# Asking for the norm rows first, building their tables behind four LN chunks, and moving one cast batch past wv's load

**Trace summary.** The page is one execution under the profiler, slowest core; times in us unless marked ns, Lnnn a source line. Parts: engine busy times, 40 slices in busy tenths (PEclk is TensorE's granted clock), DMA queues, the critical chain, the costliest instruction groups (busy, mean ns, idle before and its releaser), DMA issues.

```text
span 2968.7 us, 43605 instructions; the slowest of 8 cores (2956.6 to 2968.7 us)
## 1 busy us (share of the span) xinstructions
PE 2788.3 (94%) x15104; PEld 1356.5 (46%) x15104; DVE 997.0 (34%) x2470; ACT 759.7 (26%) x1640; POOL 226.5 (8%) x369
## 2 busy tenths in 40 slices
PE   4879978888888999999999999999999999999999
PEld 2434434554555444444444444444444444444444
DVE  4544567676662444333000333000333000333000
ACT  3433337776778111211000111000111000111000
POOL 0011124443420000000000000000000000000000
PEclk9989989999999999999999999999999999999999
DMA  8697967788756333545555545555545555545563
GB/s 185 126 146 112 116 87 93 108 114 101 108 114 122 128 142 128 197 151 169 179 182 180 168 151 168 180 180 182 167 152 167 181 186 180 163 153 166 182 192 99
DMA packets 109841, 445.47 MB, mean 150 GB/s; under 512 B 13632, under 2 KB 13888, under 8 KB 101440
## 3 DMA queue, kind: packets, MB, share of 16 engines
q1 hardware_dynamic: 89856, 335.58, 34.9%
q0 software_dynamic: 9984, 90.19, 22.7%
q10 hardware_dynamic: 9792, 16.91, 1.6%
HBM read 499.25 MB, written 100.66 MB: 202 GB/s over the span
## 4 chain that ended last, share of the span: by engine, by line
PE 81%; ACT 5%; DMA 5%; DVE 4%; issue 3%; DVEq 1%; POOL 1%; ACTq 0%; POOLq 0%; SPq 0%
PE b L1131 30%; PE b L1103 30%; PE b L1056 8%; PE b L909 4%; ACT pt L841 3%; PE b L1009 3%; PE b L1028 2%; DMA xa<-x 2%; DMA wv<-wvp 2%; PE b L946 2%; PE b L935 1%; DMA kwb<-kwr 1%; DVE bn L523 1%; ACT sqj L820 1%; PE b L895 1%
## 5 line engine op out<-in xcount | busy, mean ns | idle before, releaser
L1131 PE MATMUL b<-wr,act 128*128 128x512 bf16 x4096 | 884.7, 379 | 0.0
L1103 PE MATMUL b<-qT,wr 128*128 128x512 bf16 x4032 | 870.9, 379 | 0.0
L1131 PEld LDWEIGHTS b<-wr,act 128*128 128x128 bf16 x4096 | 400.8, 98 | 483.3
L1103 PEld LDWEIGHTS b<-qT,wr 128*128 128x128 bf16 x4032 | 394.5, 98 | 475.5
L858 ACT ACTIVATE act<-t 128x512 bf16<-128x512 f32 x256 | 161.3, 630 | 1382.7 <-DVE t L730 1382.7
L841 ACT ACTIVATE pt<-b,nb 128x512 bf16<-128x512 f32 (+3 forms) x640 | 370.0, 621 | 106.0 <-PE b L1009 98.8
L725 DVE TENSOR_SCALAR t<-b 128x512 f32<-128x512 f32 x256 | 177.0, 691 | 555.2 <-PE b L1103 555.2
L747 DVE TENSOR_TENSOR xr<-b,xr 128x512 f32<-128x512 f32 x64 | 44.3, 691 | 837.7 <-PE b L1131 837.7
L1009 PE MATMUL b<-qT,kT 128*128 128x512 bf16 (+3 forms) x640 | 222.1, 350 | 37.9 <-ACT pt L841 25.2
L909 PE MATMUL b<-wq,ln1T 128*128 128x512 bf16 x1024 | 241.2, 390 | 14.3 <-ACT latT L811 14.3
L1028 PE MATMUL b<-v,pt 128*128 128x129 bf16 x2176 | 226.4, 221 | 10.0 <-DVE pt L681 6.6
(11 more groups left out here) (120 smaller groups left out, 1460.6 us busy)
## 6 DMA issues: line engine op xcount, KB each, us to landing
wr<-w2b SPq DMA_DIRECT2D x256, 512.0 KB, 3.8
wr<-w1b SPq DMA_DIRECT2D x252, 512.0 KB, 3.4
w1b<-w1p POOLq DMA_DIRECT2D x64, 512.0 KB, 30.9
w2b<-w2p POOLq DMA_DIRECT2D x64, 512.0 KB, 22.7
xa<-x SPq DMA_DIRECT2D x16, 1024.0 KB, 14.6
xd<-x SPq DMA_DIRECT2D x16, 1024.0 KB, 5.3
x2s<-xd SPq DMA_DIRECT2D x16, 1024.0 KB, 3.9
xr<-x2s SPq DMA_DIRECT2D x64, 256.0 KB, 4.0
```

The source lines that it names most:

```text
L1103: mm = t.matmul(bank[4 * (tb % 2) + fc % 4], wt[:, dc * 128:(dc + 1) * 128], qT[:, dc, tb * 512:(tb + 1) * 512], start=(dc == 0), stop=(dc ...
L1131: return t.matmul(bank[b0 + tcl], act[:, col, tcl * 128:(tcl + 1) * 128], wt[:, fs * 512:(fs + 1) * 512], start=(fc == 0), stop=(fc == 63))
```

**Old kernel.**

| what | value |
|---|---|
| runs | 2971.22, 2974.76, 3123.16 us (median 2974.76) |
| profiled execution | 2970.2 us, span of its slowest core 2968.7 us |
| spans of the 8 cores | 2956.6 to 2968.7 us |
| TensorE matmul busy | 2788.3 us (94%) |
| VectorE, ScalarE, GpSimd busy | 997.0, 759.7, 226.5 us |
| chain that ended last | PE 81%, ACT 5%, DMA 5%, DVE 4%, issue 3% |
| DMA in it | xa<-x 2%, wv<-wvp 2%, kwb<-kwr 1% |

**Computes.**

```python
h = layernorm(x)
q = rope(rmsnorm(h @ wq, q_norm_w))                 # wq 2048 x 2048, rope on 64 of 128
latent = h @ w_kv_down                              # 2048 x 512
k = rmsnorm(concat(rope(latent @ w_k_rope), latent @ w_k_nope), k_norm_w)
v = latent @ wv                                     # wv 512 x 2048
x = x + softmax(causal(q @ k.T / sqrt(128))) @ v @ wo
a = gelu(clip(round(layernorm(x) @ W1.T / 0.1)) * 0.1)   # W1 8192 x 2048
x = x + a @ W2.T
```

**Modification.** The two rows are asked for first, `qwb` on SyncE's queue ahead of x and `kwb` on ScalarE's ahead of the two columns. On VectorE the first four chunks of LN come ahead of the tables, and the bound moves into the loop over Q: VectorE's part to the end of tile 32, ScalarE's root to the start of tile 33, the bias to the end of tile 34. The rows and their results get another place in SBUF, which the keys use later. On GpSimd, two cast batches at 41 and 51 tiles of Q become one at 53, behind wv's load; the batches between attention's steps become eleven, one every 43 steps in place of one every 46.

```diff
-    qwb = sb("qwb", [128], F32, R2 + 12288)
-    kwb = sb("kwb", [128], F32, R2 + 12800)
-    qkm = sb("qkm", [2], F32, R2 + 13312)
-    bnd = sb("bnd", [1], F32, R2 + 13344)
+    qwb = sb("qwb", [128], F32, Z + 7168)
+    kwb = sb("kwb", [128], F32, Z + 7680)
+    qkm = sb("qkm", [2], F32, Z + 8192)
+    bnd = sb("bnd", [1], F32, Z + 8224)
...
         def sync_prog(sy):
+            sy.dma_start(out=qwb, in_=bass.AP(qwr_h.tensor, 0, [[0, 128], [1, 128]])
+                         ).then_inc(d_sm, 16)
             sy.dma_start(out=xa[0], in_=x_h[0:128, :]).then_inc(d_xa[0], 16)
...
             g.wait_ge(s_Q, 34)
             cast_batch(3)
-            g.wait_ge(s_Q, 41)
-            cast_batch(4)
             g.wait_ge(s_Q, QEND[2] + 1)
             load_cast(wv, wv_h, d_wv)
-            g.wait_ge(s_Q, 51)
-            cast_batch(5)
+            g.wait_ge(s_Q, 53)
+            cast_batch(4)
             g.wait_ge(s_Q, 57)
...
                 key_part(it)
-                if it % 46 == 20 and 6 + it // 46 < 16:
-                    cast_batch(6 + it // 46)
+                if it % 43 == 20 and 5 + it // 43 < 16:
+                    cast_batch(5 + it // 43)
...
             stats(0)
             stats(1)
             factors(0)
+            stats(2)
+            factors(1)
+            ln_copy(0)
+            stats(3)
+            factors(2)
+            ln_copy(1)
+            factors(3)
+            ln_copy(2)
+            ln_copy(3)
 
             v.wait_ge(s_sin, 2)
...
-            v.drain()
-            v.tensor_tensor(qwb, qwb, qwb, OP.mult)
...
-            v.tensor_scalar(nb, nb, 0.0, None, OP.min).then_inc(s_nb, 1)
-            stats(2)
-            factors(1)
-            ln_copy(0)
...
+            def bound_squared():
+
+                v.tensor_tensor(qwb, qwb, qwb, OP.mult)
+                v.tensor_tensor(kwb, kwb, kwb, OP.mult)
+                v.drain()
+                v.tensor_reduce(qkm[:, 0:1], qwb, axis=AX, op=OP.max)
+                v.tensor_reduce(qkm[:, 1:2], kwb, axis=AX, op=OP.max)
+                v.drain()
+                v.tensor_tensor(bnd, qkm[:, 0:1], qkm[:, 1:2], OP.mult).then_inc(s_bnd, 1)
+
+            def exp_bias():
+                v.wait_ge(s_bsq, 1)
+                v.tensor_scalar(nb, nb, -1.0, EXP_ROOM, OP.mult, OP.add)
+                v.drain()
+                v.tensor_scalar(nb, nb, 0.0, None, OP.min).then_inc(s_nb, 1)
...
                     ln_copy(LN_TR[n])
+                if n == 32:
+                    bound_squared()
+                if n == 34:
+                    exp_bias()
...
         def scalar_prog(s):
+            s.dma_start(out=kwb, in_=bass.AP(kwr_h.tensor, 0, [[0, 128], [1, 128]])
+                        ).then_inc(d_sm, 16)
             s.dma_start(out=qwc, in_=qw_h).then_inc(d_sm, 16)
             s.dma_start(out=kwc, in_=kw_h).then_inc(d_sm, 16)
-            s.dma_start(out=qwb, in_=bass.AP(qwr_h.tensor, 0, [[0, 128], [1, 128]])
-                        ).then_inc(d_sm, 16)
-            s.dma_start(out=kwb, in_=bass.AP(kwr_h.tensor, 0, [[0, 128], [1, 128]])
-                        ).then_inc(d_sm, 16)
...
             apply(0)
-            s.wait_ge(s_bnd, 1)
-            s.activation(nb, bnd, AF.Sqrt, scale=128.0).then_inc(s_bsq, 1)
             root(2)
...
             for n in range(64):
+                if n == 33:
+                    s.wait_ge(s_bnd, 1)
+                    s.activation(nb, bnd, AF.Sqrt, scale=128.0).then_inc(s_bsq, 1)
```

**Forecast.** The prediction took TensorE to bound the kernel, though standing still where the change acts. Terms of -12, -5, +1 and 0 were summed to -16 from 2974.8, giving 2958 us, range 2947 to 2970.

**Outcome.** About level: a run takes 0.34% less time than it did.

The time is 2963.07 us, median of 14 runs (2957.45 to 3337.24), against 2974.26 us (2968.94 to 3367.02) for the kernel before, run beside it. The ratio is 0.9966 with a 95% interval of 0.9956 to 0.9975: 0.34% of 2974 us, about 10 us. The profiled execution took 2960.19 us, its slowest core 2958.6 us (before 2968.7).

What follows compares the result with a forecast made beforehand.

Steps and rivals of the forecast that it cites:

- wv: End of Q: with one cast batch fewer ahead, wv's load lands before TensorE asks, removing 10.87 us idle and slow matmuls: -12 us.
- the start: Start-up: without kwb's wait, x's fifth chunk can be asked for up to 12 us sooner, of which 5 count: -5 us.
- eleventh batch: Attention: one more cast batch between its steps takes 3.86 us of GpSimd, delaying the keys' norms; about 1 us shows: +1.
- the moved bound: Q's loop: the bound on the exponent, moved there, fits into VectorE's idle time: 0 us.
- kept 5 of the 12 us: Start-up: fourth chunk waits for the first's place, loads about 14 us, and DMA engines are nearly full, so only 5 count.
- The rival that closer batches hold up the keys: Attention: closer batches delay two or three key steps by 3.86 us each, x's chunks come no sooner; about 2980 us.

**Why the prediction was about right, and which term of it was not.**

The forecast was 2958 us with a range of 2947 to 2970, as a sum of -12 for wv, -5 for the start, +1 for an eleventh batch in attention and 0 for the moved bound. (2974.8 less 16 is 2958.8; 2958 is that with the fraction dropped.) The measured 2963 us lies in the range; the gain was 10 us where 16 were forecast. In a second comparison the same kernel took 0.54% less than the kernel before, 16 us of 2968.2. That this meets the forecast is in part luck: measured one by one, wv gave 11 to 13 us where 12 were forecast, the start 2 to 3 where 5 were, and the eleventh batch showed no cost where 1 was.

**wv: right, and the main cause.** TensorE had stood still for 10.9 us at the end of Q until wv landed. The forecast said that wv's load stood behind cast batches in its queue, and that with one fewer it would land before TensorE asks. It landed 14.6 us after its issue in place of 49.6, and the stop is gone. With GpSimd's part of the change alone (one cast batch fewer ahead of wv's load, eleven in attention) the kernel took 2959.92 us (ratio to the kernel before 0.9958, 0.9941 to 0.9975), and 2954.70 us (0.9955, 0.9941 to 0.9969) the second time; with all the rest of the change and the batches as before it took 2968.53 us (1.0011, 0.9983 to 1.0040), and TensorE waited 10.05 us for wv. The size was right as well: the way from the last chunk's statistics to the first matmul on wv shrank by 9.7 us (170.9 to 161.2, mean of the cores) and the rest of Q by 1.7, together 11.4 where 12 were forecast. The Trainium skill (DMA: Bandwidth & Descriptors, "Two DMAs through the same engine are not ordered") says that within one queue of one DMA engine descriptors start in order. The trace agrees: behind a batch whose last piece landed 36 us after wv's issue, wv took 49.6 us and landed 14 us behind that piece; with its queue empty it took 14.6, with the DMA engines 0.45 busy in the 20 us before its issue in place of 0.95.

**The start: right in sign, sized about twice too large.** The step that failed is the one that kept 5 of the 12 us by which the fifth chunk could come sooner once the tables no longer hold up LN's third chunk. The fifth chunk did come sooner, landing at 38.8 us in place of 51.2 (means of the cores), but the start no longer hung on it: its statistics began only 3 us sooner, at 48.3 in place of 51.3. They stand behind the fourth chunk in VectorE's program, and the fourth chunk's load waits for the first one's place in SBUF: its statistics began at 34.5 to 35.9 us in four profiles with the new order and the rows first, against 35.9 to 36.7 in three with the old start. So Q began 1 to 2 us sooner (44.7 to 46.1 us against 46.1 to 46.9). With the rows back at their old place in the queue the first chunk's statistics began 4.6 us sooner than with the whole change (8.9 against 13.5), and still the fourth began at 34.4 us and the time was the same within the intervals. On the slowest core the chain of waits then runs over loads that the change leaves alone: wq to 38.5 us, wkv to 63.4, wq's second part to 83.6, and the last chunk of x, 42.7 us from issue to landing after and 42.8 before. Two of the eight cores hung on these weight loads before the change too, so they lay close behind the rows' wait. In all, the last chunk's statistics ended at 210.7 to 214.3 us in the five profiles with the new start (mean 212.8) and at 213.4 to 216.5 in the three without it (mean 214.8), 2 us. By the times it is 1.7 us for the start without GpSimd's part (2966.6 against 2968.3, averages), and 3.0 us on top of GpSimd's part (2951.7 against 2954.7), each near the limit of what the measurement resolves.

**The moved bound: 0, as forecast.** It lies in the stretch from the last chunk's statistics to the first matmul on wv. With GpSimd's part in place that stretch took 161.1 to 161.7 us in four profiles with the bound inside it, and 161.3 in both with the bound at the start.

**The eleventh batch: 0, not +1.** Attention, from the first score to the last, took 523.4 and 524.7 us with eleven batches and the old start, and 524.7 with ten before: no cost shows, and 1 us would be within what differs from one profile to the next. The rival that closer batches hold up the keys, at 2980 us, did not come about.

**What the sum had no term for.** In the first profile of the whole change attention was 2.5 us longer than before (527.2 against 524.7), which hid part of the gain there. It was 524.1 us in the second profile, so it isn't a cost of the change. What differed in that execution is open, and so is why the first comparison gave 10 us and the second 16; their intervals just meet (0.9956 to 0.9975 and 0.9931 to 0.9960).

**What to carry to other kernels.**

A load that the next stage needs should find its queue empty: look at what the same engine issued before it and when that drains, not at the time of its issue alone. A like sight is left in this kernel, across queues: the last chunk of x, asked for from SyncE's at 173 us, still takes 42.7 us to land, where the median chunk takes 15.3. Two cast batches are issued from GpSimd's at 156 and 189 us, the DMA engines are 0.88 to 1.10 busy from 170 to 220 us, and TensorE stands still for 11.1 us until that chunk has passed LN (11.2 before). That the casts delay it is not shown: moving a batch there wasn't tried. A background transfer can move past such a load where a later stage has room for it, as attention had here for one batch more. Taking one wait off the chain of a start-up pays only up to the next wait behind it, so follow the chain two or three steps further, and on every core, before an earlier request is given a price.

**What was not expected of the hardware.**

Two rows of 64 KB, asked for ahead of x, put off the first chunk's statistics by 4.6 us (13.5 against 8.9 us, means of the cores), although each issue takes its engine about 0.4 us. The rows themselves landed after 8.1 and 10.7 us in place of 22.5 and 28.5, while the DMA engines were 0.65 to 0.98 busy (the first 30 us, in steps of 10). One row stood ahead of x on SyncE's queue, the other on ScalarE's; which of the two cost the time wasn't tried. The Trainium skill (DMA: Bandwidth & Descriptors, "Issuing engines are not separate DMA queues") says that loads of all issuing engines run on the same 16 DMA engines and interleave there. The trace agrees: in the kernel before, `kwb`'s 64 KB, asked for from ScalarE's queue, took 28.5 us to land while x and wq, asked for from SyncE's and GpSimd's, kept these engines 0.65 to 1.03 busy.
